# Maxima of two attentions subtracted by 8 products of 256 columns instead of 16 of 128

### Which function is being tuned?

```python
x = x + tanh(g_xattn[0]) * retention(layernorm(x), ctx, ctx)        # stage a
x = x + tanh(g_ffn[0]) * top2_of_8_experts(layernorm(x))            # stage b
x = x + tanh(g_xattn[1]) * attention(q=layernorm(x), k=ctx, v=ctx)  # stage c
x = x + tanh(g_ffn[1]) * attention_with_mixed_weights(layernorm(x)) # stages d, e
# both attentions: 16 heads of 16 channels, 128 tokens
att = softmax(einsum('bhqd,bhkd->bhqk', qh, kh) * scale, axis=-1)
y = einsum('bhqk,bhkd->bhqd', att, vh)
```

### What was edited?

The selection matrices become two (one per pair of heads) instead of four, the turned maxima are evicted twice, once with the rows of odd heads at zero and once with those of even heads at zero, and each product covers two heads, 256 columns. `pick` now holds two columns of the pair and two of the parity; the number of columns is the same. In the lists of steps only line breaks differ.

```diff
-        sel = sb("sel", GH, P, dt=F32R)
+        sel = sb("sel", KT, P, dt=F32R)
...
-        mxt = {s: sb(f"{s}_mxt", P, dt=F32R) for s in "ce"}
+        mxt = {s: sb(f"{s}_mxt", 2, P, dt=F32R) for s in "ce"}
...
-                    for j in range(GH):
-                        ins = nc.gpsimd.tensor_scalar(sel[:, j], ones[:, :], c["pick"][:, j:j + 1], None, ALU.mult)
+                    for m in range(KT):
+                        ins = nc.gpsimd.tensor_scalar(sel[:, m], ones[:, :], c["pick"][:, m:m + 1], None, ALU.mult)
...
             def shifts(s, t):
                 act.wait_ge(sem[f"{s}_mt.full"], t + 1)
                 after(act, f"{s}_u.full", t)
-                copy(mxt[s][:, :], psum(f"{s}_mt", t)[:, 0:P]).then_inc(sem[f"{s}_mt.free"], 1)
+                if t == 0:
+                    landed(act, "pick")
+                for odd in range(2):
+                    last = nc.scalar.activation(mxt[s][:, odd], psum(f"{s}_mt", t)[:, 0:P], ACT.Copy, scale=c["pick"][:, KT + odd:KT + odd + 1])
+                last.then_inc(sem[f"{s}_mt.free"], 1)
...
             def shifted(s, t):
-                for j in range(GH):
+                for m in range(KT):
                     for g in range(NG):
-                        ins = nc.tensor.matmul(psum(f"{s}_u{g}", t)[:, j * P:(j + 1) * P], sel[rows(g), j], mxt[s][rows(g), :],
-                                               start=False, stop=j == GH - 1, tile_position=(RG * g, 0))
+                        ins = nc.tensor.matmul(psum(f"{s}_u{g}", t)[:, m * D:(m + 1) * D], sel[rows(g), m],
+                                               mxt[s][rows(g)].rearrange("p o q -> p (o q)"), start=False, stop=m == KT - 1,
+                                               tile_position=(RG * g, 0))
                 return ins
...
+    row = np.arange(P)[:, None] % RG
...
-        "pick": (np.arange(P)[:, None] % RG == np.arange(GH)[None, :]) | (np.arange(P)[:, None] % RG == np.arange(GH)[None, :] + GH),
+        "pick": np.concatenate([row % GH // 2 == np.arange(KT), row % 2 == np.arange(2)], axis=1),
```

More of the change, by code:

```diff
@@ L87 @@
         b_g0.0 b_g0.1 we_lo2.0 b_g1.0 b_g1.1 b_g2.0 b_g2.1 a_r.2 a_r.3 b_g3.0 b_g3.1 b_g4.0 b_g4.1 b_w0.0 b_w1.0 b_w0.1 b_w1.1
-        b_w2.0 b_w2.1 we_lo3.0 a_o.2 b_st.2 a_o.3 b_st.3 setup.0 b_be.0 b_ag.2 b_ag.3 setup_rows.0 b_lo.1 b_be.1 b_nm.2 b_nm.3 b_m0a.0
-        b_m0b.0 b_m1a.0 b_m1b.0 b_m2a.0 b_m2b.0 b_m3a.0 b_g0.2 b_g0.3 b_g1.2 b_g2.2 b_g1.3 b_m3b.0 b_m0a.1 b_g2.3 b_lo.2 b_g3.2
-        b_g4.2 b_g3.3 b_g4.3 c_st.0 c_ag.0 b_w0.2 b_m0b.1 b_w1.2 b_w0.3 b_m1a.1 b_w2.2 b_w1.3 b_m1b.1 c_nm.0 b_m2a.1 b_m2b.1 b_m3a.1
@@ L91 @@
[L91 to L98, removed]
@@ L99 @@
-        d_w0.3 e_z0.0 d_w1.3 d_c2.2 d_c1.3 d_w2.3 d_b0.3 d_b1.3 e_z1.0 e_m0.2 e_m1.2 e_m2.2 e_m3.2 e_z0.1 e_mh.2 e_ml.2 e_m0.3
-        e_m1.3 e_m2.3 e_m3.3 d_c2.3 e_mh.3 e_ml.3 e_z1.1 e_z3.0 e_z2.1 e_z3.1 e_z0.2 e_z1.2 e_z3.2 e_o.0 e_o.1 e_z0.3 e_z1.3 e_z2.3
-        e_z3.3 e_o.2 e_o.3
+        b_w2.0 b_w2.1 we_lo3.0 a_o.2 b_st.2 a_o.3 b_st.3 setup.0 b_be.0 b_ag.2 b_ag.3 setup_rows.0 b_lo.1 b_be.1 b_nm.2 b_nm.3
+        b_m0a.0 b_m0b.0 b_m1a.0 b_m1b.0 b_m2a.0 b_m2b.0 b_m3a.0 b_g0.2 b_g0.3 b_g1.2 b_g2.2 b_g1.3 b_m3b.0 b_m0a.1 b_g2.3 b_lo.2
@@ new lines @@
+        b_g3.2 b_g4.2 b_g3.3 b_g4.3 c_st.0 c_ag.0 b_w0.2 b_m0b.1 b_w1.2 b_w0.3 b_m1a.1 b_w2.2 b_w1.3 b_m1b.1 c_nm.0 b_m2a.1 b_m2b.1
+        b_m3a.1 b_m3b.1 c_st.1 c_ag.1 b_w2.3 b_be.2 b_lo.3 b_m0a.2 b_m0b.2 b_m1a.2 b_m1b.2 c_m0.0 c_m1.0 c_m2.0 c_m3.0 c_mh.0 b_be.3
+        b_m2a.2 b_m2b.2 b_m3a.2 c_ml.0 b_m3b.2 c_m0.1 c_m1.1 c_m2.1 c_m3.1 c_st.2 c_ag.2 c_mh.1 c_ml.1 b_m0a.3 b_m0b.3 b_m1a.3
+        b_m1b.3 b_m2a.3 b_m2b.3 b_m3a.3 b_m3b.3 c_st.3 c_z0.0 c_z1.0 c_ag.3 c_z2.0 c_z3.0 c_o.0 d_st.0 d_ag.0 c_m0.2 c_m1.2 c_m2.2
@@ new lines @@
+        d_nm.0 c_m3.2 c_mh.2 c_ml.2 c_z0.1 c_z1.1 c_z2.1 c_z3.1 c_m0.3 c_m1.3 c_m2.3 d_h.0 c_m3.3 d_hb.0 c_mh.3 c_o.1 d_g0.0 c_ml.3
+        d_g1.0 d_st.1 d_g2.0 d_ag.1 d_i.0 c_z0.2 d_w0.0 c_z1.2 d_w1.0 c_z2.2 d_w2.0 c_z3.2 d_c0.0 d_c2.0 d_c1.0 d_h.1 d_b0.0 c_o.2
+        d_hb.1 d_st.2 d_b1.0 d_ag.2 c_z0.3 d_g0.1 c_z1.3 d_g1.1 c_z2.3 d_g2.1 c_z3.3 d_w0.1 d_i.1 d_c1.1 d_w1.1 c_o.3 d_w2.1 d_st.3
+        d_c0.1 d_b0.1 d_ag.3 d_h.2 d_b1.1 d_hb.2 d_c2.1 d_g0.2 e_m0.0 e_m1.0 e_m2.0 e_m3.0 d_g1.2 e_mh.0 d_g2.2 e_ml.0 d_i.2 d_w0.2
@@ L102 @@
+        d_c1.2 e_m0.1 e_m1.1 d_c0.2 d_h.3 d_w1.2 d_hb.3 d_b0.2 d_w2.2 e_m2.1 d_b1.2 e_m3.1 d_g0.3 e_mh.1 d_g1.3 e_ml.1 d_g2.3 d_i.3
+        d_c0.3 d_w0.3 e_z0.0 d_w1.3 d_c2.2 d_c1.3 d_w2.3 d_b0.3 d_b1.3 e_z1.0 e_m0.2 e_m1.2 e_m2.2 e_m3.2 e_z0.1 e_mh.2 e_ml.2
+        e_m0.3 e_m1.3 e_m2.3 e_m3.3 d_c2.3 e_mh.3 e_ml.3 e_z1.1 e_z3.0 e_z2.1 e_z3.1 e_z0.2 e_z1.2 e_z3.2 e_o.0 e_o.1 e_z0.3 e_z1.3
+        e_z2.3 e_z3.3 e_o.2 e_o.3
     """,
@@ L104 @@
         a_ve.0 a_rs.0 a_ve.1 a_rs.1 a_ka.0 a_ka.1 fill.0 a_ve.2 a_ve.3 a_rs.2 a_rs.3 a_nm.3 we_lo0.0 a_ka.3 b_ve.0 b_ve.1 b_rs.0
-        b_rs.1 a_qa.3 b_ve.2 b_ve.3 b_rs.2 b_rs.3 select.0 c_ve.0 c_rs.0 c_ve.1 c_rs.1 c_nm.1 c_ve.2 c_rs.2 c_nm.2 c_xb.0
-        c_ve.3 c_rs.3 c_nm.3 c_xb.1 d_xb.0 d_ve.0 d_rs.0 c_xb.2 c_xb.3 d_ve.1 d_rs.1 d_nm.1 d_ve.2 d_rs.2 d_nm.2 d_ve.3 d_rs.3
-        d_nm.3 d_xb.1 e_z2.0 e_z2.2 d_xb.2 d_xb.3
+        b_rs.1 a_qa.3 b_ve.2 b_ve.3 b_rs.2 b_rs.3 select.0 c_ve.0 c_rs.0 c_ve.1 c_rs.1 c_nm.1 c_ve.2 c_rs.2 c_nm.2 c_xb.0 c_ve.3
+        c_rs.3 c_nm.3 c_xb.1 d_xb.0 d_ve.0 d_rs.0 c_xb.2 c_xb.3 d_ve.1 d_rs.1 d_nm.1 d_ve.2 d_rs.2 d_nm.2 d_ve.3 d_rs.3 d_nm.3
+        d_xb.1 e_z2.0 e_z2.2 d_xb.2 d_xb.3
     """,
```

### What does the profiler show before the change?

The page is one execution under the profiler, slowest core; times in us unless marked ns, Lnnn a source line. Parts: engine busy times, 40 slices in busy tenths (PEclk is TensorE's granted clock), DMA queues, the critical chain, the costliest instruction groups (busy, mean ns, idle before and its releaser), DMA issues.

```text
span 126.7 us, 3590 instructions; the slowest of 8 cores (125.5 to 126.7 us)
## 1 busy us (share of the span) xinstructions
PE 116.5 (92%) x1264; PEld 97.2 (77%) x1264; DVE 99.4 (78%) x321; ACT 56.1 (44%) x152; POOL 38.7 (31%) x77
## 2 busy tenths in 40 slices
PE   6977999999999989999999998899996999979891
PEld 6866998998888768776878877687785988667660
DVE  0345999579989996989895999798897979994671
ACT  4011092375520136110717646364575688539800
POOL 0226789500192016000718601706080001000240
PEclk9999988888999999999999999999999999999999
DMA  3999999999810000000000000000000000000022
GB/s 82 202 278 294 302 321 319 359 349 357 287 59 5 0 3 5 0 0 0 5 5 0 0 5 0 5 3 0 0 5 0 0 5 10 0 0 5 0 83 83
DMA packets 3185, 10.89 MB, mean 86 GB/s; under 512 B 352, under 2 KB 1120, under 8 KB 2912
## 3 DMA queue, kind: packets, MB, share of 16 engines
q1 hardware_dynamic: 3168, 10.67, 27.1%
HBM read 10.14 MB, written 0.52 MB: 84 GB/s over the span
## 4 chain that ended last, share of the span: by engine, by line
PE 65%; DVE 14%; issue 8%; DMA 7%; SPq 2%; DVEq 1%; POOL 1%; ACT 0%
PE bank L950 40%; PE bank L983 7%; DMA held<-data 7%; PE bank L993 6%; PE bank L1010 6%; DVE held L760 3%; PE bank L955 3%; PE bank L1000 2%; SPq L319 2%; PE bank L1123 1%; DVE held L606 1%; DVE b_wt L738 1%; DVE e_ty L788 1%; DVEq L301 1%; DVE e_smx L767 1%
## 5 line engine op out<-in xcount | busy, mean ns | idle before, releaser
L452 ACT ACTIVATE held<-bank 128x512 f32<-128x512 f32 x32 | 16.7, 607 | 11.0 <-PE bank L1000 10.8
L760 DVE SCALAR_TENSOR_TENSOR held<-bank,b_wt,held 128x256 f32<-128x256 f32 x32 | 15.3, 480 | 1.5 <-PE bank L950 0.2
L950 PE MATMUL bank<-held 128*128 128x128 f32 (+1 forms) x80 | 13.5, 315 | 1.5 <-DMA held<-data 1.5
L950 PEld LDWEIGHTS bank<-held 128*128 128x128 f32 x80 | 11.5, 204 | 2.2 <-DMA held<-data 1.8
L950 PE MATMUL bank<-we_h,b_th 128*128 128x512 f32 x32 | 11.6, 445 | 0.0
L950 PE MATMUL bank<-we_h,b_tl 128*128 128x512 f32 x32 | 10.2, 398 | 0.0
L767 DVE TENSOR_REDUCE c_smx<-bank 128x4 f32<-128x512 f32 x16 | 10.1, 680 | 0.1
L950 PE MATMUL bank<-we_l,b_th 128*128 128x512 f32 x32 | 10.1, 397 | 0.0
L767 DVE TENSOR_REDUCE e_smx<-bank 128x4 f32<-128x512 f32 x16 | 10.0, 679 | 0.1
L942 DVE SCALAR_TENSOR_TENSOR d_wx<-held,d_e 128x512 f32 x12 | 8.7, 741 | 1.8 <-issue 0.9
L950 PE MATMUL bank<-d_t,d_wx 128*128 128x128 f32 x64 | 8.9, 284 | 0.0
(11 more groups left out here) (168 smaller groups left out, 273.6 us busy)
## 6 DMA issues: line engine op xcount, KB each, us to landing
held<-data SPq DMA_DIRECT2D x1, 3072.0 KB, 26.2
held<-data SPq DMA_DIRECT2D x4, 512.0 KB, 11.7
held<-data SPq DMA_DIRECT2D x5, 256.0 KB, 9.1
held<-data SPq DMA_DIRECT2D x3, 384.0 KB, 8.7
held<-data SPq DMA_DIRECT2D x1, 1024.0 KB, 16.0
held<-data SPq DMA_DIRECT2D x1, 640.0 KB, 27.1
out<-e_out SPq DMA_DIRECT2D x4, 128.0 KB, 1.7
held<-data SPq DMA_DIRECT2D x1, 320.0 KB, 6.0
```

The costliest lines, as they stand in the source:

```text
L452: nc.scalar.activation(pt[s][g][:, :, :], tiles(psum(f"{s}_u{g}", t)), ACT.Exp).then_inc(sem[f"{s}_u.free"], 1)
L760: nc.vector.scalar_tensor_tensor(stream[t], psum(s[:4], t)[:, i * D:(i + 1) * D], b_wt[now][:, e:e + 1], stream[t], ALU.mult, ALU.add).the ...
L950: return nc.tensor.matmul(dst, lhs, rhs, start=k == 0, stop=k == last)
```

### What were the times without the change?

| | before |
|---|---|
| median (3 runs) | 128.49 us (128.13 to 128.55) |
| the profiled execution | 128.5 us |
| its span, slowest core | 126.7 us |
| TensorE busy (matmul) | 116.5 us, 92% |
| VectorE busy | 99.4 us, 78% |
| ScalarE busy | 56.1 us, 44% |
| GpSimd busy | 38.7 us, 31% |
| chain that ended last | PE 65%, DVE 14%, issue 8%, DMA 7% |

### What was expected?

The prediction took TensorE, busy 92% of the span, to bound the kernel where the change acts. Its terms, -0.3 - 0.7 + 0.6 = -0.4 us, led from 128.49 to 128.1 us, range 127.3 to 128.9.

### What happened to the run time?

The kernel now needs 1.1% more time.

The changed kernel takes 129.82 us (median of 11 runs, 129.38 to 131.13) where the kernel before takes 128.58 us in the same rounds (11 runs). The ratio is 1.0109, with a 95% interval from 1.0075 to 1.0144: it is 1.2 us slower.

A forecast was written before the change was run, and what follows sets the result against it.

The forecast's parts named there:

- Two terms of the sum: Faster products on TensorE, -0.3 us in the first attention and -0.7 us in the second; two exposed ScalarE evictions, +0.6 us.
- The products get faster, 0.40 to 0.23 us a group: TensorE's products subtracting the maxima, once per tile and attention: 256 columns save 0.17 us a group, 1.4 us over eight.
- The strongest case against the forecast: Width does not speed up the maxima-subtracting products; exposed evictions and delayed exponentials remain, 129.1 us; slower was given 0.17.
- Of these gains 1.0 us reaches the end, 0.3 us of the first attention and all 0.7 us of the second: First attention: 0.3 of 0.7 us counts, as VectorE's queue follows its third and fourth groups; second: all four groups, 0.7 us.
- The extra eviction costs 0.27 to 0.35 us: ScalarE's second eviction of the turned maxima per tile takes 0.27 to 0.35 us, where one took 0.29 us.
- Six of eight are hidden, two are exposed, +0.6 us: Products hide six extra evictions; in the second attention's tiles 0 and 2 they are exposed, twice 0.3 us.
- the two places that were named: Second attention, tiles 0 and 2: score products overwrite the turned maxima's bank right after the transpose, exposing 0.3 us each.
- The sum, -0.4 us: Whole kernel: -0.3 - 0.7 + 0.6 = -0.4 us, from 128.49 to 128.1 us.

### Why was the prediction wrong?

The kernel became 1.2 us slower (129.82 against 128.58 us, ratio 1.0109), where 128.1 us, slightly faster, had been forecast. **The main cause is the second eviction of the turned maxima by ScalarE, with its column of masks.** It makes the eviction 0.35 us longer (0.63 instead of 0.28 us), and three times this comes out as a wait of TensorE that nothing hides. With the second eviction alone, and the products left at 128 columns, the kernel took 129.45 us against 127.64 (ratio 1.0136), and its trace has the last output step 1.09 us later, 0.34, 0.35 and 0.36 us of it at three places.

Two terms of the sum failed, by about 0.5 us each: the extra evictions cost 1.09 us and not 0.6, and the faster products gained 0.48 us and not 1.0. Point by point:

- *The products get faster, 0.40 to 0.23 us a group.* Right: 0.23 to 0.24 us, and what follows them directly starts 0.16 us earlier. The strongest case against the forecast was that width would not help; it was not what happened. The Trainium skill, "TensorE: Matmul & The Clock Gate", section "Back-to-back issue gap", has 134 cycles for an isolated product of 128 columns and 262 for one of 256, and says that the isolated gap is too low for short products in a stream. By the isolated gaps, as an estimate, four and two such products per row group both take 0.22 us at 2.4 GHz. The trace agrees for the wide ones (0.23 to 0.24) and not for the narrow ones (0.40), and the measurement decides.
- *Of these gains 1.0 us reaches the end, 0.3 us of the first attention and all 0.7 us of the second.* This step failed. With the wide products alone and one eviction the kernel took 127.67 us against 127.64. At the values of the last tile 0.48 us of gain was left in its trace, 0.25 us from the first attention, near the forecast (0.20 against a second trace of the kernel before), and 0.23 us from the second. There TensorE runs into waits for other engines sooner: what tile 2's products save, it waits longer for VectorE's maxima of tile 3 (0.41 instead of 0.25 us). The last output step was only 0.13 us earlier, because on seven of eight cores it waited for an output store that had itself become slow (2.8 to 3.6 us from issue to landing on the eight cores, against 1.4 to 1.8). That last part had no place in the forecast, and whether it is chance is not shown: the slow stores fall together with a 16 KB transfer of the instruction queue, and why it comes at that time is open.
- *The extra eviction costs 0.27 to 0.35 us.* At the top of the range: 0.35. An eviction of 128 columns took 0.275 us with a constant scale and 0.365 with a column of scales, and two in a row overlap by 0.10: 0.45 and 0.63 us. The Trainium skill, "ScalarE: Activation LUTs", section "What ACT_TABLE_LOAD costs", gives 93 ns more for each operand that is a column, and about 93 ns of overlap; the traces agree, with 90 and 100 ns. With constant scales in both evictions, which leaves the masks out, the changed kernel took 127.87 us against 127.64 (ratio 1.0012), so the columns of masks alone decide between no change and a slower kernel.
- *Six of eight are hidden, two are exposed, +0.6 us.* This step failed too, and by it the kernel became slower. It asked only whether the products that read the maxima, or that overwrite their bank, had to wait. But the eviction also stands in ScalarE's list ahead of other work. In tile 2 of the first attention TensorE waits for a bank that ScalarE's eviction of the next normalized tile empties, right behind the two masked ones (0.35 us). Behind tile 1 of the second attention, ScalarE goes on without a gap to four key evictions and the exponentials, and TensorE waits 0.35 us for the bank that the first exponential empties. At both places ScalarE had been done at most 0.04 us earlier than needed in the kernel before, so its whole delay came out. Of the two places that were named, tile 0 of the second attention costs 0.35 us; tile 2's 0.32 us are gone by the next tile, where TensorE had been waiting anyway.
- *The sum, -0.4 us.* The two parts add up: 1.09 us later with the eviction alone and 0.48 us earlier with the wide products alone, both at the values of the last tile, make +0.61 us, and the changed kernel has +0.60 to +0.62 us there. At the last output step it is +0.65 to +0.66 us, in three traces, as a mean over the eight cores.
- *The rest of the 1.2 us* is not in that stretch and not in the start, which the two kernels reached within 0.02 us of each other on one chip. The time is that of the slowest core, and in three of four executions of the changed kernel on that chip one core had a granted clock of 0.987 and was 1.0 to 1.6 us longer than the mean of the cores; of seven of the kernel before, none. On another chip the kernel before had such a core in three of 19 executions, the second eviction alone in two of four, the wide products alone in one of ten, two evictions with constant scales in none of ten, and a fifth execution of the changed kernel, on a third chip, had none. So it is more frequent where the waits are long, but not peculiar to the change. Where in the kernel the clock falls, and that the waits bring it about, is not shown.

### What carries over to other kernels?

A longer step on an engine that is busy 44% of the time is not paid only by those who read its result. Go down that engine's own list from the step, past everything that follows without a gap, and ask of each entry whose bank or buffer it frees, and how much earlier than needed: here two of the three waits came out that way, and both places had no time to spare before, although no wait showed there yet. And a gain of 0.16 us at a time, 1.3 us in eight groups, is worth only what the next wait for another engine leaves of it: here 0.48 us. The column of scales in one short instruction cost more than that: with constants in its place the values of the last tile came 0.66 us earlier.

### What did the runs show of the hardware?

- Sixteen fp32r products of 32 rows and 128 columns, in four row groups, took 0.40 us, eight of 256 columns 0.24 us, for the same 2,048 columns at the full granted clock. The plain float32 products showed no such gain: the scores with 256 columns took 1.07 to 1.15 us, those with 128 columns 1.10 to 1.17.
- A column of scales costs an ACTIVATE of 128 columns 0.09 us, and neighbours overlap by only 0.10 us. So a second one behind the first adds 0.17 us with constants and 0.26 with columns, plus 0.09 for the first one's own column.
- TensorE began 0.36 us after the end of the ScalarE instruction that emptied its bank, at four places of both kernels (0.45 us on three of 16 cores at one place of the kernel before, and 0.39 us once after). Where the profile named another engine for such a wait, this constant distance told which one it was.
- The store of the second output tile, 128 KB, landed 1.4 to 1.8 us after its issue, and 2.2 to 3.6 us after it on the 17 of 64 traced cores where a 16 KB transfer of the instruction queue ran in between.
- Steps repeat to 0.02 us between the three traces of the changed kernel, and to 0.06 us between the two of the kernel before, once the loads have landed, on different chips too. So the means of single steps show differences that the total time, with its interval of a third of a per cent, doesn't.
